# A depthwise convolution on TensorE in patches of 8 rows by 2 columns, with its filter bands loaded in groups of four steps

## The chip, the cores and the metric

The program runs on the 8 cores of one Trainium2 chip, one launch, without traffic between cores. Each core works on 4 of the 16 images. The metric is the device time of the slowest core. Engines: PE (TensorE, matrix products, weight loads shown apart as PEld), DVE (VectorE), ACT (ScalarE), POOL (GpSimd) and SP (SyncE), which issues most of the DMAs.

## The reference

Two layers over x of shape (16, 512, 64, 64), float32, each with a residual:

```python
# layer 0: g = groupnorm(x, 32 groups)
key = softmax(K_w @ g + K_b, over the 4096 pixels)       # 49 maps an image
filters = einsum('bcn,bnk->bck', g, key)                 # 512 filters of 7x7 an image
filters = conv0_w @ filters + conv0_b                    # over channels
filters = relu(layernorm(filters) * ln_w + ln_b)
filters = conv1_w @ filters + conv1_b
x = x + depthwise_conv7x7(g, filters, pad 3)
# layer 1: g = groupnorm(x); fft2; the first and last 64 rows of channels mixed by two complex weights; ifft2
x = x + real(ifft2(mixed))
```

Of layer 1 each core makes the part of its block of 64 channels, for which layer 0's result has to be complete.

## The kernel before

Four stages follow one another, each a block of its own at whose end all engines meet: *prepare* (statistics, softmax and filters of four images), *forward* (Fourier transform of the block channels), *mix* (the complex channel mixing, one product set for each of 33 rows of frequencies, with weights of 2 MB each in a ring of five) and *backward*.

The depthwise convolution of layer 0 is cut into 64 steps of 16 channels, and these steps fill the gaps of the first three stages: 36 stand in prepare, 13 in forward, 15 in mix. 16 of them are *block steps* (4 an image; their results go to y_blk in DRAM and are read back by layer 1), 48 are *rest steps* (24 for each of the images 0 and 1; their results are outputs). `order_steps` (line 84) sets which step goes where; `PE_AT`, `DVE_AT`, `ACT_AT`, `SP_AT` say at which slot of an image's 26 slots each piece of the preparation is issued; a new image begins every 19 slots.

A step is a depthwise convolution made into matrix products. The 128 partitions hold 4 channels x 8 rows (a row of every 8) x 4 copies of the image, each copy shifted by one column. The stationary matrix is a *band*: for 4 channels and 8 output rows, 32 columns wide, the filter's rows slid along the diagonal. A product has 512 columns, 8 blocks of rows by 64 columns. Seven filter columns need two groups of copies (`jq`), and the rows reach over two blocks (`s`), so that each quad of channels takes 4 products and a step 16; four quads write the four partition quarters of one PSUM bank. In the trace each product shows as two matmul records.

Around a step, in this order:
- SP loads the step's image rows into `xs[0:32]` (`load`, line 195), three steps ahead.
- POOL writes the group means into the padding (`rims`, line 213) and spreads the bands over the channel mask into `ws` (`expand`, line 228).
- ACT copies the rows shifted by one column to partitions 32 to 63 (`copy`), DVE the 64 shifted by two to 64 to 127 (`shift`).
- PE runs `products(n, 0)` and `products(n, 1)`, with preparation pieces between them; it waits for the shift, the expansion and the evacuation of step n−2.
- ACT evacuates the bank with the bias (`evacuate`, line 251), SP stores it (`store`, line 201).

The bands come from DVE, go through DRAM (`band_out`, line 461) and are read back in overlapping windows of 32 floats, 128 bytes each (`bands_in`, line 466): as soon as an image's band is stored, SP issues all of it, in 8 DMAs of 256 windows for the block channels and, for images 0 and 1, 8 more of 1,536 windows for the rest. They stay in SBUF for the whole kernel. `load_image` (line 308) reads y_blk back for the forward stage, in runs of 256 bytes. SP issues all of these in one order, and waits in it.

## Time and profile before

| | us |
|---|---|
| median of 3 runs | 1049.8 (1044.83 to 1050.56) |
| profiled execution | 1050.36 |
| its slowest core's span | 1048.4 |
| spans of the eight cores | 1010.4 to 1048.4 |
| granted TensorE clock, by core | 0.832 to 0.846 of full speed |
| PE, DVE, ACT, POOL busy | 680.5, 348.7, 271.6, 188.1 |
| DMA packets, of them under 512 B | 110193, 57440 |

Stages of the profiled core, by the instructions that begin in them: prepare from 0 to about 598 us (its first conv step at 164), forward to 734, mix to 1008, backward to the end. The busy time of an engine is the sum of its instructions, matmul ends are modelled, and an idle stretch is put down to the semaphore that came last. "issue" names idle time for which the profile shows no wait.

### The profile page before, as it was taken

To read this page: it belongs to the slowest core of one execution; us is meant where nothing else is said; L and a number is where in the kernel's file an instruction comes from. 1 tells how busy PE (TensorE), PEld (TensorE's weight loads), DVE (VectorE), ACT (ScalarE), POOL (GpSimd) and SP (SyncE) were. 2 spreads that over 40 slices of the span, in tenths; PEclk is the share of its full clock that TensorE was granted. 3 is DMA by queue.
4 is the path that set the end of the run, shared out by engine and by line. 5 is a ranking of instruction groups with operands and counts; after the bars stand their busy time and mean duration, and the time that the engine had idled before them with its cause. 6 is when DMAs were issued, how large, how long until landed. Compare 5 with 4: busy or idle time off the path is not lost. (4 is left out here: it accounts for less than half of the span.)

```text
span 1048.4 us, 18908 instructions; the slowest of 8 cores (1010.4 to 1048.4 us)
## 1 busy us (share of the span) xinstructions
PE 680.5 (65%) x8282; PEld 331.8 (32%) x8282; DVE 348.7 (33%) x662; ACT 271.6 (26%) x275; POOL 188.1 (18%) x326
## 2 busy tenths in 40 slices
PE   0076496548882838795694579387677686876754
PEld 0041351114320204231132235153443352543444
DVE  2523543425430345342013242332232222322235
ACT  0001013213313312324214246255232232231100
POOL 2000003203311212323114122142111111010000
PEclk9988677878895878798887689688888888989987
DMA  8986729791477591343686446437799998998767
GB/s 227 237 240 209 273 68 167 216 274 57 149 170 155 188 281 57 112 122 129 205 192 183 93 151 231 96 111 221 236 330 291 304 314 301 312 324 303 273 119 227
DMA packets 110193, 213.49 MB, mean 204 GB/s; under 512 B 57440, under 2 KB 71648, under 8 KB 98720
## 3 DMA queue, kind: packets, MB, share of 16 engines
q1 hardware_dynamic: 105504, 145.18, 50.1%
q10 hardware_dynamic: 4608, 67.11, 18.8%
q8 instruction: 65, 1.06, 0.4%
q14 instruction: 16, 0.13, 0.1%
HBM read 181.26 MB, written 31.00 MB: 202 GB/s over the span
## 5 line engine op out<-in xcount | busy, mean ns | idle before, releaser
L282 PE MATMUL conv_ps<-xs,ws 128*32 128x512 f32 x2048 | 287.3, 691 | 17.2 <-issue 7.2
L265 DVE COPY xs<-xs 64x2512 f32<-64x2512 f32 x64 | 96.2, 1503 | 355.3 <-ACT xs L248 354.9
L248 ACT COPY xs<-xs 32x2516 f32<-32x2516 f32 x64 | 146.4, 2288 | 235.9 <-POOL xs L226 235.3
L221 POOL TENSOR_TENSOR xs<-xs,rowrim 32x512 f32<-32x512 f32 x64 | 68.9, 1076 | 625.4 <-DMA xs<-in_x_steps 625.4
L830 PE MATMUL taps_ps<-x_t,e_t 128*64 128x512 f32 x256 | 77.2, 724 | 93.3 <-DMA x_t<-in_x_turned 65.5
L282 PEld LDWEIGHTS conv_ps<-xs,ws 128*32 128x32 f32 x2048 | 63.4, 121 | 182.3 <-issue 171.6
L238 POOL TENSOR_TENSOR ws<-bands,ch_mask 128x256 f32<-128x256 f32 x128 | 80.4, 644 | 120.3 <-DMA bands<-band 120.3
L576 DVE BATCH_NORM_STATS2 stats<-xt 128x6 f32<-128x512 f32 x128 | 77.4, 678 | 60.8 <-DMA xt<-in_x_pix 60.4
L1341 PE MATMUL m_ps<-xt,xr 128*32 128x64 f32 x3328 | 61.9, 232 | 25.4 <-issue 25.1
L257 ACT ACTIVATE stage<-conv_ps,cbias 128x512 f32<-128x512 f32 x64 | 43.9, 686 | 132.7 <-PE conv_ps L282 132.0
L1341 PEld LDWEIGHTS m_ps<-xt,xr 128*32 128x32 f32 x3328 | 56.9, 118 | 41.9 <-issue 41.8
L797 PE MATMUL turn_ps<-xt,kws 128*64 128x512 f32 x256 | 63.2, 640 | 0.0
L830 PEld LDWEIGHTS taps_ps<-x_t,e_t 128*64 128x64 f32 x256 | 18.0, 158 | 140.0 <-issue 91.7
L1253 DVE COPY xr<-xk 64x256 f32<-64x256 f32 x66 | 26.6, 403 | 95.2 <-PE m_ps L1341 94.0
L1298 ACT COPY yk<-m_ps 128x512 f32<-128x512 f32 x33 | 19.3, 586 | 149.4 <-PE m_ps L1341 149.2
L1370 PE MATMUL c_ps<-yt,gw 128*128 128x512 f32 (+1 forms) x34 | 22.4, 744 | 26.5 <-DVE yt L1271 26.5
L226 POOL COPY xs<-rim 32x108 f32<-32x108 f32 x128 | 37.7, 331 | 0.0
L797 PEld LDWEIGHTS turn_ps<-xt,kws 128*64 128x64 f32 x256 | 24.8, 147 | 34.3 <-issue 30.3
L772 PE MATMUL head_ps<-mv,group_avg 128*128 128x4 f32 x8 | 1.9, 310 | 50.2 <-DVEq L584 50.2
L1263 DVE COPY yc<-u_ps 128x256 f32<-128x256 f32 (+1 forms) x34 | 18.3, 607 | 46.3 <-PE u_ps L1353 46.2
L847 PE MATMUL tail_ps<-fil,c0w 128*128 128x49 f32 x128 | 24.5, 375 | 10.9 <-DVEq L666 10.9
L1445 PE MATMUL d_ps<-gh,zb 128*128 128x128 f32 x128 | 19.5, 321 | 15.2 <-DMA zb<-cols 15.2
(123 smaller groups left out, 519.3 us busy)
## 6 DMA issues: line engine op xcount, KB each, us to landing
xt<-in_wts ACTq DMA_DIRECT2D x22, 2048.0 KB, 12.9
xt<-in_x_pix SPq DMA_DIRECT2D x64, 512.0 KB, 10.5
x_t<-in_x_turned SPq DMA_DIRECT2D x32, 1024.0 KB, 7.6
xs<-in_x_steps SPq DMA_DIRECT2D x64, 315.0 KB, 4.4
y_rest<-stage SPq DMA_DIRECT2D x48, 256.0 KB, 4.0
wk<-in_wts ACTq DMA_DIRECT2D x6, 2048.0 KB, 10.5
xt<-in_wts SPq DMA_DIRECT2D x4, 2048.0 KB, 9.2
spec<-xh SPq DMA_DIRECT2D x2, 2112.0 KB, 7.3
```

Of the source, the lines that this page charges most:

```text
L221: self.nc.gpsimd.tensor_tensor(rows, rows, self.rowrim[0:QP, img, quads].unsqueeze(3).broadcast_to([QP, QUADS, 2, W]), ALU.add).then_inc(s ...
L226: self.nc.gpsimd.tensor_copy(cells[:, :, :, lo:lo + PAD], mean).then_inc(self.rimmed, 1)
L238: self.nc.gpsimd.tensor_tensor(self.ws[:, n % WR, :, s], win.unsqueeze(2).broadcast_to([P, QUADS, QCH, WIN // 2]), self.ch_mask[:].unsquee ...
L248: self.nc.scalar.copy(self.xs[QP:2 * QP, n % XR, :, 0:ERUN - 1], self.xs[0:QP, n % XR, :, 1:ERUN]).then_inc(self.copied, 1)
L257: self.nc.scalar.activation(self.stage[:, n % ST], self.ps[n % 2][:], ACT.Identity, bias=self.cbias[:, img, quad // QUADS:quad // QUADS + ...
L265: self.nc.vector.tensor_copy(self.xs[2 * QP:4 * QP, n % XR, :, 0:ERUN - 2], self.xs[0:2 * QP, n % XR, :, 2:ERUN]).then_inc(self.shifted, 1)
L282: ins = self.nc.tensor.matmul(self.ps[n % 2][QP * q:QP * (q + 1), :], lhs, rhs, start=s == 0 and jq == 0, stop=s == 1 and jq == JQ - 1)
L576: done(v.bn_stats(stats[:, t, k, :], xt[:, t, k * NB:(k + 1) * NB]))
L797: ins = mm(turn_ps[i % 2][TK * h:TK * h + TK, :], kws[:, t, :], xt[:, t, HALF * h + NB * i:HALF * h + NB * (i + 1)], start=t == 0, stop=t ...
L830: ins = mm(taps_ps[TK * h:TK * h + TK, :], lhs, x_t[:, n % 2, u, :], start=i == 0, stop=i == 15)
L1253: v.tensor_copy(dst, xk[part, g % 2, :, kx % KG, :].rearrange("p b (k r) -> p k r b", r=RI)).then_inc(laid, 1)
L1341: ins = mm(m_ps[kx % 2][QP * q:QP * (q + 1), FCH * m8:FCH * (m8 + 1)], xr[:, kx % 2, m, :], wk[kx % WRING][:, s, m], start=s == 0, stop=s ...
```

## The change

The patch of a product changes from 8 rows x 1 column of 4 channels to 8 rows x 2 columns of 2 channels: the 32 columns of the stationary matrix are now 2 output columns x 2 channels x 8 rows. The 4 copies of the image become 8 column positions (4 copies x 2 columns, held as even and odd columns in the partitions), so that seven filter columns and both output columns are covered at once, and `jq` goes away. A product has 256 columns, 8 blocks of rows by 32 column pairs. A step still has 16 channels, now 8 pairs in two halves of a bank, and 16 products. What follows from it:
- A pair of channels has a band of its own, so band and windows double: 754 KB an image go out and 65,536 windows of 128 bytes come back instead of 32,768.
- The bands no longer stay in SBUF. They are loaded in 16 groups of four steps into a ring of six (`load_bands`), each group with 8 DMAs of 512 windows, as SP passes the steps and as far as the bands are known. Steps are ordered in fours of one kind.
- `rims` has four operations instead of three, `evacuate` two of 256 columns instead of one of 512, each with its bias.
- y_blk is stored in halves and read back in 2 DMAs of 4,096 runs of 128 bytes an image instead of 4 of 1,024 runs of 256. Constant matrices of the transforms have their rows and columns permuted to match.

```diff
--- before.py
+++ after.py
@@ -42,33 +42,43 @@
 EROWS = 8
 KBLK = H // EROWS + 1
 WP = W + 2 * PAD
-ERUN = KBLK * WP
+JW = 2
+WB, WO = WP // JW, W // JW
+ERUN = KBLK * WB
 COPIES = 4
-JQ = 2
+JT = COPIES * JW
 QP = P // COPIES
-QCH = P // (COPIES * EROWS)
-QUADS = P // (QCH * EROWS)
-SLOTS = QCH * QUADS
+PCH = QP // (JW * EROWS)
+QUADS = P // QP
+HALVES = 2
+PAIRQ = QUADS * HALVES
+SLOTS = PCH * PAIRQ
 BAND = 3 * EROWS - 1
-QROW = COPIES * QCH * BAND * JQ
-WIN = 2 * EROWS * JQ
+PROW = JT * PCH * BAND * JW
+WIN = 2 * EROWS * JW
 BLOCK_STEPS, REST_STEPS = FCH // SLOTS, REST // SLOTS
+GSTEPS = BLOCK_STEPS
+GPAIRS = GSTEPS * PAIRQ
+BR = 6
 XR, WR, ST = 3, 4, 3
...
-FORWARD_REST = 2
...
     for s in range(READY[-1]):
         due = PREP_STEPS * sum(share[:s + 1]) / sum(share) > len(order) + 0.5
-        ready = next((x for x in (blocks, rest) if x and x[0][0] < s), None) if due else None
+        if len(order) % GSTEPS == 0:
+            group = next((x for x in (blocks, rest) if x and x[0][0] < s), None)
+        ready = group if due else None
         slots.append(len(order) if ready else None)
         if ready:
             order.append(ready.pop(0)[1])
     early = len(order)
-    order += [i for _, i in rest[:FORWARD_REST] + blocks + rest[FORWARD_REST:]]
+    while len(order) % GSTEPS:
+        order.append(group.pop(0)[1])
+    order += [i for _, i in blocks + rest]
     return order, slots, early
...
-        self.xs = sb("xs", [P, XR, QUADS, ERUN])
-        self.bands = sb("bands", [P, len(STEPS) * QUADS, WIN])
-        self.ws = sb("ws", [P, WR, QUADS, 2, QCH, WIN // 2])
-        self.ch_mask = sb("ch_mask", [P, QCH])
+        self.nc, self.x_steps, self.band, self.y_blk, self.y_rest = nc, x_steps, band, y_blk, y_rest
+        self.xs = sb("xs", [P, XR, PAIRQ, ERUN])
+        self.bands = sb("bands", [P, BR, GPAIRS, WIN])
+        self.ws = sb("ws", [P, WR, PAIRQ, 2, PCH, WIN // 2])
...
     def store(self, sp, n):
-        img, quad, at = STEPS[ORDER[n]]
-        sp.wait_ge(self.evacuated, n + 1)
-        dst = self.y_blk[img, at] if quad < BLOCK_QUADS else self.y_rest[at]
-        sp.dma_start(dst, self.stage[:, n % ST]).then_inc(self.stored[n % ST], 16)
+        img, pair, at = STEPS[ORDER[n]]
+        sp.wait_ge(self.evacuated, HALVES * (n + 1))
+        src = self.stage[:, n % ST]
+        if pair < BLOCK_PAIRS:
+            sp.dma_start(self.y_blk[img, at].rearrange("h p f -> p h f"), src.rearrange("p (h f) -> p h f", h=HALVES)
+                         ).then_inc(self.stored[n % ST], 16)
+        else:
+            sp.dma_start(self.y_rest[at], src).then_inc(self.stored[n % ST], 16)
+
+    def load_bands(self, sp, g):
+
+        img, pair, _ = STEPS[ORDER[GSTEPS * g]]
+        sp.wait_ge(self.band_stored, 16 * (img + 1))
+        if g >= BR:
+            sp.wait_ge(self.expanded, 2 * GSTEPS * (g - BR + 1))
+        for e in range(EROWS):
+            row = self.band[img, pair, JW * e:JW * e + WIN]
+            src = bass.AP(row.tensor, row.offset, [[BAND * JW, JT * PCH], [PROW, GPAIRS], [1, WIN]])
+            sp.dma_start(self.bands[e::EROWS, g % BR], src).then_inc(self.bands_in[g % BR], 16)
...
     def rims(self, pool, n):
 
-        img, quad, _ = STEPS[ORDER[n]]
+        img, pair, _ = STEPS[ORDER[n]]
+        pool.wait_ge(self.rims_set, img + 1)
+        if n:
+            pool.wait_ge(self.rimmed, RIM_OPS * n)
+        pairs = self.rim[0:QP, img, pair:pair + PAIRQ].unsqueeze(2)
+        self.nc.gpsimd.tensor_tensor(
+            self.edge[0:QP], pairs.broadcast_to([QP, PAIRQ, EDGE]),
+            self.edge_mask[0:QP].unsqueeze(1).broadcast_to([QP, PAIRQ, EDGE]), ALU.mult).then_inc(self.edged, 1)
         pool.wait_ge(self.xs_in[n % XR], 16 * (n // XR + 1))
-        pool.wait_ge(self.rims_set, 3 * img + 3)
-        cells = self.xs[0:QP, n % XR].rearrange("p q (k w) -> p q k w", w=WP)
-        quads = slice(quad, quad + QUADS)
-        rows = cells[:, :, ::KBLK - 1, PAD:PAD + W]
+        cells = self.xs[0:QP, n % XR].rearrange("p q (k w) -> p q k w", w=WB)
+        self.nc.gpsimd.tensor_copy(cells[:, :, :, ::WB - 1], pairs.unsqueeze(3).broadcast_to([QP, PAIRQ, KBLK, 2])
+                                   ).then_inc(self.rimmed, 1)
+        pool.wait_ge(self.edged, n + 1)
+        rows = cells[:, :, ::KBLK - 1, 2:WO + 1]
         self.nc.gpsimd.tensor_tensor(
-            rows, rows, self.rowrim[0:QP, img, quads].unsqueeze(3).broadcast_to([QP, QUADS, 2, W]), ALU.add
+            rows, rows, self.edge[0:QP, :, 2 * KBLK:].unsqueeze(3).broadcast_to([QP, PAIRQ, 2, WO - 1]), ALU.add
         ).then_inc(self.rimmed, 1)
-        mean = self.rim[0:QP, img, quads].unsqueeze(2).unsqueeze(3).broadcast_to([QP, QUADS, KBLK, PAD])
-        for lo in (0, PAD + W):
-            self.nc.gpsimd.tensor_copy(cells[:, :, :, lo:lo + PAD], mean).then_inc(self.rimmed, 1)
+        sides = cells[:, :, :, 1:WO + 2:WO]
+        self.nc.gpsimd.tensor_tensor(
+            sides, sides, self.edge[0:QP, :, 0:2 * KBLK].rearrange("p q (k s) -> p q k s", s=2), ALU.add
+        ).then_inc(self.rimmed, 1)
 
     def expand(self, pool, n):
 
-        img = STEPS[ORDER[n]][0]
+        g = n // GSTEPS
         if n >= WR:
             pool.wait_ge(self.step_done, n - WR + 1)
-        pool.wait_ge(self.bands_in[img][STEPS[ORDER[n]][1] >= BLOCK_QUADS], 16 * EROWS)
-        q0 = QUADS * ORDER[n]
-        for s in range(2):
-            lo = (1 - s) * EROWS * JQ
-            win = self.bands[:, q0:q0 + QUADS, lo:lo + WIN // 2]
+        pool.wait_ge(self.bands_in[g % BR], 16 * EROWS * (g // BR + 1))
+        q0 = PAIRQ * (n % GSTEPS)
+        shape = [P, PAIRQ * 2, PCH, EROWS]
+        wins = self.bands[:, g % BR, q0:q0 + PAIRQ].rearrange("p q (s e o) -> p o (q s) e", s=2, o=JW)
+        dst = self.ws[:, n % WR].rearrange("p q s c (o e) -> p o (q s) c e", o=JW)
+        for o in range(JW):
             self.nc.gpsimd.tensor_tensor(
-                self.ws[:, n % WR, :, s], win.unsqueeze(2).broadcast_to([P, QUADS, QCH, WIN // 2]),
-                self.ch_mask[:].unsqueeze(1).unsqueeze(3).broadcast_to([P, QUADS, QCH, WIN // 2]), ALU.mult
-            ).then_inc(self.expanded, 1)
+                dst[:, o], wins[:, o].unsqueeze(2).broadcast_to(shape),
+                self.ch_mask[:].unsqueeze(1).unsqueeze(3).broadcast_to(shape), ALU.mult).then_inc(self.expanded, 1)
...
     def evacuate(self, act, n):
-        img, quad, _ = STEPS[ORDER[n]]
-        act.wait_ge(self.step_done, n + 1)
+        img, pair, _ = STEPS[ORDER[n]]
         act.wait_ge(self.cbias_set, img + 1)
         if n >= ST:
             act.wait_ge(self.stored[n % ST], 16 * (n // ST))
-        self.nc.scalar.activation(self.stage[:, n % ST], self.ps[n % 2][:], ACT.Identity,
-                                  bias=self.cbias[:, img, quad // QUADS:quad // QUADS + 1]).then_inc(self.evacuated, 1)
+        act.wait_ge(self.step_done, n + 1)
+        for half in range(HALVES):
+            part = slice(NB // HALVES * half, NB // HALVES * (half + 1))
+            self.nc.scalar.activation(self.stage[:, n % ST, part], self.ps[n % 2][:, part], ACT.Identity,
+                                      bias=self.cbias[:, img, pair // PAIRQ, half:half + 1]).then_inc(self.evacuated, 1)
...
-    def products(self, pe, n, s):
-
-        if s == 0:
+    def products(self, pe, n, half):
+
+        if half == 0:
             pe.wait_ge(self.shifted, n + 1)
             pe.wait_ge(self.expanded, 2 * (n + 1))
             if n >= 2:
-                pe.wait_ge(self.evacuated, n - 1)
-        for jq in range(JQ):
+                pe.wait_ge(self.evacuated, HALVES * (n - 1))
+        part = slice(NB // HALVES * half, NB // HALVES * (half + 1))
+        for s in range(2):
             for q in range(QUADS):
-                lhs = self.ws[:, n % WR, q, s].rearrange("p c (e q) -> p (c e) q", q=JQ)[:, :, jq]
-                rhs = self.xs[:, n % XR, q, :].rearrange("p (k w) -> p k w", w=WP)[
-                    :, s:s + KBLK - 1, COPIES * jq:COPIES * jq + W]
-                ins = self.nc.tensor.matmul(self.ps[n % 2][QP * q:QP * (q + 1), :], lhs, rhs,
-                                            start=s == 0 and jq == 0, stop=s == 1 and jq == JQ - 1)
-        if s == 1:
+                pair = QUADS * half + q
+                lhs = self.ws[:, n % WR, pair, 1 - s].rearrange("p c w -> p (c w)")
+                rhs = self.xs[:, n % XR, pair].rearrange("p (k w) -> p k w", w=WB)[:, s:s + KBLK - 1, 0:WO]
+                ins = self.nc.tensor.matmul(self.ps[n % 2][QP * q:QP * (q + 1), part], lhs, rhs, start=s == 0, stop=s == 1)
+        if half:
             ins.then_inc(self.step_done, 1)
...
-        src = self.y_blk[i].rearrange("s p f -> (s p f)").rearrange("(n t h w) -> t h n w", t=T, h=H, w=W)
-        for t in range(T):
-            sp.dma_start(self.img[H * (i % 2):H * (i % 2 + 1), i // 2, GN_CH * t:GN_CH * (t + 1)], src[t]
+        src = self.y_blk[i].rearrange("s b p f -> (s b p f)").rearrange("(c o h w) -> o h c w", o=JW, h=H, w=WO)
+        for o in range(JW):
+            sp.dma_start(self.img[H * (i % 2):H * (i % 2 + 1), i // 2, :, WO * o:WO * (o + 1)], src[o]
                          ).then_inc(self.img_in[i // 2], 16)
...
-                sp.wait_ge(band_stored, 16 * (b + 1))
-                sp.sem_inc(sp_passed, 1)
-                parts = [(0, BLOCK_QUADS, FIRST[b])]
-                if b < OWN:
-                    parts.append((2 * BLOCK_QUADS, QUADN - 2 * BLOCK_QUADS, FIRST[b] + BLOCK_STEPS))
-                for part, (lo, nq, first) in enumerate(parts):
-                    for e in range(EROWS):
-                        row = band[b, lo, JQ * e:JQ * e + WIN]
-                        src = bass.AP(row.tensor, row.offset, [[BAND * JQ, P // EROWS], [QROW, nq], [1, WIN]])
-                        sp.dma_start(conv.bands[e::EROWS, QUADS * first:QUADS * first + nq, :], src
-                                     ).then_inc(conv.bands_in[b][part], 16)
+                known[0] = b
+
+            def next_bands(done):
+                last = next((i for i, k in enumerate(ORDER) if STEPS[k][0] > known[0]), NSTEP) // GSTEPS - 1
+                conv.upto("bands", min(last, (done + 1) // GSTEPS + BR - 1), lambda g: conv.load_bands(sp, g))
...
                     conv.store(sp, n)
+                    done[0] = n
+                next_bands(done[0])
...
                 for n in steps_at(*place):
                     conv.upto("load", n + XR, lambda m: conv.load(sp, m))
                     conv.store(sp, n)
+                    conv.upto("bands", (n + 1) // GSTEPS + BR - 1, lambda g: conv.load_bands(sp, g))
                     if n + 1 == BLOCK_DONE[-1]:
                         spectral.load_image(sp, conv, IMGS - 1)
```

Where the order moves, as the program has it. The end of prepare and the start of forward on SP; a row is a line of the kernel, the tile written and read, its shape and how many follow one another. Before:

```order
L464 DMA band<-bandw 128x736
L199 DMA xs<-in_x_steps 32x2520
L205 DMA y_rest<-stage 128x512
L477 DMA bands<-band 16x16x32 x8
L313 DMA xt<-y_blk 64x16x64 x4
L199 DMA xs<-in_x_steps 32x2520
L205 DMA y_rest<-stage 128x512
L319 UNCONDITIONAL_BRANCH
L934 UNCONDITIONAL_BRANCH
L937 DMA half_avg<-in_half_avg 128x128
```

After:

```order
L504 DMA band<-bandw 128x1472
L215 DMA xs<-in_x_steps 32x2520
L225 DMA y_rest<-stage 128x512
L355 DMA xt<-y_blk 64x64x32 x2
L215 DMA xs<-in_x_steps 32x2520
L225 DMA y_rest<-stage 128x512
L236 DMA bands<-band 16x32x32 x48
L361 UNCONDITIONAL_BRANCH
L975 UNCONDITIONAL_BRANCH
L978 DMA half_avg<-in_half_avg 128x128
```

The band loads of image 3 stood ahead of the read-back of image 2 and were 8; now 48 stand behind the last step's store, and the block's end (the branch) behind them.

The steps in forward up to the read-back of image 3, on SP. Before:

```order
L306 DMA wk<-in_wts 128x4096
L199 DMA xs<-in_x_steps 32x2520
L205 DMA y_rest<-stage 128x512
L199 DMA xs<-in_x_steps 32x2520
L205 DMA y_rest<-stage 128x512
L199 DMA xs<-in_x_steps 32x2520
L205 DMA y_blk<-stage 128x512
L306 DMA xt<-in_wts 128x4096
L199 DMA xs<-in_x_steps 32x2520
L205 DMA y_blk<-stage 128x512
```

After:

```order
L348 DMA wk<-in_wts 128x4096
L215 DMA xs<-in_x_steps 32x2520
L222 DMA y_blk<-stage 128x2x256
L215 DMA xs<-in_x_steps 32x2520
L222 DMA y_blk<-stage 128x2x256
L215 DMA xs<-in_x_steps 32x2520
L222 DMA y_blk<-stage 128x2x256
L348 DMA xt<-in_wts 128x4096
L215 DMA xs<-in_x_steps 32x2520
L222 DMA y_blk<-stage 128x2x256
L236 DMA bands<-band 16x32x32 x8
L355 DMA xt<-y_blk 64x64x32 x2
```

The block steps of image 3 are now the stage's first four (steps 36 to 39) instead of its third to sixth (38 to 41), and one more group of bands stands ahead of the read-back.

## Rows read from the trace of the kernel before

**Rows 1.** The page: busy time of each engine, its share of the span, instructions.

```profile
PE 680.5 (65%) x8282; PEld 331.8 (32%) x8282; DVE 348.7 (33%) x662; ACT 271.6 (26%) x275; POOL 188.1 (18%) x326
```

**Rows 2.** Stretches: from:to, length, busy us of engines, granted clock, DMA share, GB/s.

```profile
243.00:320.00 77.00, 59.28 (x380) 25.66 (x377) 35.24 (x85) 25.50 (x20) 19.64 (x35) 0.86 0.50 125
302.00:321.40 19.40, 11.38 (x70) 3.59 (x70) 6.27 (x6) 8.07 (x6) 3.76 (x7) 0.85 0.97 152
341.00:408.00 67.00, 43.78 (x262) 12.19 (x262) 25.49 (x37) 18.36 (x15) 16.20 (x27) 0.86 0.67 205
408.00:487.00 79.00, 65.02 (x410) 27.07 (x411) 34.69 (x82) 27.35 (x23) 20.47 (x35) 0.81 0.29 87
533.00:598.00 65.00, 41.66 (x274) 20.15 (x270) 18.92 (x46) 22.20 (x16) 18.68 (x35) 0.77 0.69 167
598.00:734.00 136.00, 94.17 (x1100) 50.03 (x1100) 44.82 (x68) 63.03 (x83) 39.88 (x70) 0.83 0.56 162
734.00:1008.00 274.00, 194.98 (x4914) 114.40 (x4910) 71.81 (x129) 66.78 (x77) 31.60 (x60) 0.88 0.88 288
```

**Rows 3.** The same for line 282 alone: PE and weight loads.

```profile
156.00:598.00 442.00, 159.79 (x1152) 35.04 (x1152) 0.81 0.59 162
243.00:320.00 77.00, 29.88 (x212) 6.32 (x208) 0.86 0.50 125
408.00:487.00 79.00, 34.40 (x240) 7.14 (x240) 0.81 0.29 87
533.00:598.00 65.00, 27.90 (x196) 6.49 (x192) 0.77 0.69 167
598.00:734.00 136.00, 55.18 (x448) 13.90 (x448) 0.83 0.56 162
734.00:1008.00 274.00, 72.34 (x452) 14.50 (x448) 0.88 0.88 288
```

**Rows 4.** The page: groups, busy us, mean ns of one | idle before, releaser.

```profile
L282 PE MATMUL conv_ps<-xs,ws 128*32 128x512 f32 x2048 | 287.3, 691 | 17.2 <-issue 7.2
...
L221 POOL TENSOR_TENSOR xs<-xs,rowrim 32x512 f32<-32x512 f32 x64 | 68.9, 1076 | 625.4 <-DMA xs<-in_x_steps 625.4
...
L257 ACT ACTIVATE stage<-conv_ps,cbias 128x512 f32<-128x512 f32 x64 | 43.9, 686 | 132.7 <-PE conv_ps L282 132.0
```

**Rows 5.** Order of time on PE: start, length, what, records.

```profile
296.65 1.93 PE L282 MATMUL conv_ps<-xs,ws 128*32 128x512 f32 x16
...
769.41 2.08 PE L1341 MATMUL m_ps<-xt,xr 128*32 128x64 f32 x128
```

**Rows 6.** In order of time: SyncE's issues, forward on DVE and PE.

```profile
302.01 19.25 SPq L477 DMA_DIRECT2D bands<-band  x16
...
588.09 5.18 SPq L477 DMA_DIRECT2D bands<-band  x8
593.43 5.26 SPq L313 DMA_DIRECT2D xt<-y_blk  x4
...
601.57 4.84 DVE L995 BATCH_NORM_STATS2 st<-xt 128x6 f32<-128x512 f32 x8 [5.59 <-PEq L319]
...
607.18 0.56 PE L1078 MATMUL s_ps<-mv,half_avg 128*128 128x4 f32 x2 [16.44 <-DVEq L1001]
...
673.29 0.59 PE L1078 MATMUL s_ps<-mv,half_avg 128*128 128x4 f32 x2 [17.47 <-DVEq L1001]
```

**Rows 7.** Mix: copies on ACT, and the page's row of weight loads.

```profile
766.10 0.59 ACT L1304 COPY zt<-c_ps 128x512 f32<-128x512 f32 x1 [3.61 <-PE c_ps L1370]
...
970.90 0.59 ACT L1304 COPY zt<-c_ps 128x512 f32<-128x512 f32 x1 [2.20 <-PE c_ps L1370]
...
983.95 0.59 ACT L1304 COPY zt<-c_ps 128x512 f32<-128x512 f32 x1 [2.20 <-PE c_ps L1370]
...
995.21 0.59 ACT L1304 COPY zt<-c_ps 128x512 f32<-128x512 f32 x1 [0.45 <-PE c_ps L1370]
...
xt<-in_wts ACTq DMA_DIRECT2D x22, 2048.0 KB, 12.9
```

164 lines of the change are left out of this document (91 added, 73 removed).

## The prediction

> **What bounds the kernel now.** I read the page first, then the busy time of each stage, the conv's share of each stage, SyncE's issues in order of time, and last the pace of the mix stage.
>
> The profiled core spans 1048.4 us; the execution took 1050.4, 0.6 over the median of 1049.8, and the sum is made against 1050.4. PE is busy 65%, and no other engine over a third [rows 1]. That is a mean over stages, and the stages differ [rows 2]:
> - In the prepare stage after the first conv step (156 to 598 us) stretches of two kinds alternate. In 243 to 320, 408 to 487 and 533 to 598 PE works for 166 of 221 us, mostly filling its own queue. In the others (341 to 408 stands for them) the pixel and turned images come in; PE works 44 of 67 us and waits for them.
> - In the forward stage PE works 94 of 136 us. Two holes are large: 16.44 us at 607.18, where everyone waits until SyncE has left the prepare block, and 17.47 us at 673.29, where the statistics wait for the last image read back from DRAM [rows 6].
> - In the mix stage PE works 195 of 274 us and the DMA engines are busy 0.88 of the time.
>
> The conv takes 287.3 us of PE [rows 4]: 159.8 in prepare, of which 92.2 in the three stretches where PE is the path, 55.2 in forward, 72.3 in mix [rows 3].
>
> **What the products cost.** Eight products stand as 16 matmul records. With 512 columns they take 1.93 us at the full clock, with 64 columns 128 records take 2.08 us, so 16 take 0.26 [rows 5]. Straight between: 0.26 + (1.93 − 0.26) × 192/448 = 0.98 us for 256 columns, half. The number of products and weight loads stays (16 in a step, now two groups of eight). The mean step, at the clock it gets, goes from 287.3/64 = 4.49 us to about 2.27. Bounds: 64-column pieces from below (0.26), no gain from above; I take 0.98, since one row at either side gives a line. PE loses 141 us of busy time. Where that lands:
> - *Prepare.* Half of 92.2 is 46; DVE's norm chain and the softmax chain show through when the filler is thinner, so I pass 0.75 of it: 35. Half of the other 67.6 is 34; it lies beside image loads, and I pass 0.45: 15. Together −50 (bounds −20 to −75).
> - *Forward.* The pieces stand one behind the other on PE. Six steps precede the hole at 673; they would only widen it, but image 3's block steps are now 36 to 39 instead of 38 to 41 of the order, so its read-back starts two steps earlier. Both move together: −12. The seven steps behind it give 7 × 1.9 = −13. Sum −25 (bounds −12 to −37).
> - *Mix.* Pairs with conv steps come every (970.90 − 766.10)/12 = 17.07 us, one without every 11.26 [rows 7]. A conv step's 72.3/15 = 4.8 us is thus all on the path, and half of it over 14 pairs would give −34. But the DMA engines are busy at 0.88 over the stage [rows 2], and the same bytes would have to come in 14% less time. Weights land 12.9 us after their issue [rows 7], four products (34 us) ahead of need, so the ring can lend about 21 us. I take −22 (bounds −8 to −34).
>
> **What the bands cost.** A 128-byte run is one packet. Before: 32,768 of them, in 16 DMAs of 256 runs for images 0 and 1 (and 16 for 2 and 3) and 16 of 1,536. After: 128 DMAs of 512 runs, 65,536 packets. On SyncE eight of 256 runs took 5.18 us (0.65 each) and 16 of both kinds 19.25 us [rows 6], so one of 1,536 about (19.25 − 5.18)/8 = 1.76. By line one of 512 takes 0.65 + 1.11 × 256/1280 = 0.87; from below 0.65. I take 0.8. By place in the order:
> - *End of prepare.* Groups 9 to 14 are issued in one go behind the last step's store: 48 DMAs, 38 us, where 8 took 5.2. SyncE was already the last to leave the block: it is still issuing at 598.7, and DVE starts only at 601.57, released by the sequencers' barrier [rows 6]. Behind it on SyncE stand the forward stage's constants and its loads, and every engine waits. Nothing covers it: +33 (bounds +26 to +36).
> - *Image 2's read-back* stands ahead of it: 8,192 runs of 128 bytes instead of 4,096 of 256, which took 5.26 us of issue [rows 6]. With the packets as the price, it doubles at most: +4.5 (0 to +5.3). Images 0 and 1 lie inside the stage: +2 (0 to +10).
> - *Inside prepare.* Group loads of 24, 32 and 16 DMAs stand where 16, 16 and 8 stood: 19, 26 and 13 us against 19.3, 19.3 and 5.2. Step loads queue behind them, and POOL, ACT and PE behind those. Of 14 us more I pass half: +7 (−3 to +14).
>
> Where bands are loaded now, in 302 to 321, the DMA engines are busy at 0.97 and move 152 GB/s, against 288 in mix at 0.88 [rows 2]: small packets fill the engines with little data. The Trainium skill (DMA: Bandwidth & Descriptors, Specifications) says the same as a rule, that a transfer below 512 bytes is read, modified and written and misses the full rate; it speaks against a change that doubles the 128-byte runs. If the engines alone set the pace, 24,576 packets would take 24,576/14,336 × 19.25 = 33 us at the end of prepare [rows 6]; with the issue price it is 38. The two are close, and I stay with the issue price.
>
> **The small parts.** POOL's rim work goes from an addition of 512 elements a partition (1076 ns) [rows 4] and two copies of 108 to operations of 160, 144, 496 and 144, the first of them ahead of the wait for the load. Behind the load stand 784 elements instead of 728, about 0.1 us by that row, and one operation's start. It is hidden unless a step is waited for, then 64 × 0.1 = 6 at most. ACT evacuates in two halves: one took 686 ns for 512 columns [rows 4], the pair costs between 686 and 1372; I take 0.9, +14 us on an engine at 25%, of which PE sees nothing, as it waits only for the evacuation two steps back. On DVE the band is written by 4 copies instead of 7. The three together: 0 (−2 to +8). The order otherwise puts block and rest steps in fours, which moves no work between stages: 36, 13 and 15 steps as before.
>
> Sum: −50 − 25 − 22 + 33 + 4.5 + 2 + 7 = −50.5; 1050.4 − 50.5 = 1000 us (its own range 970 to 1030).
>
> **The rivals.**
> - *A, the path is PE's everywhere.* The whole 141 us of conv time comes off less what a step in a gather stretch hides. For: in mix a pair without conv is shorter by the full conv time. Against: where images are loaded PE idles a third of the time [rows 2]. −75 − 37 − 34 + 46.5 = −99.5: 951 us.
> - *B, the freed time turns into waits.* The step's loop (load, rims, copy, shift) and the images set prepare, the DMA engines the mix, and with PE emptier its granted clock sinks: in 734 to 1008 it is 0.88 with PE busy 71%, in 533 to 598 0.77 at 64% [rows 2]. The lower bounds and a little, −27 − 18 − 12 + 46.5 = −10.5: 1040 us.
> - *C, SyncE becomes the bound: slower.* If one DMA of 512 runs costs as much as one of 1,536 (1.76 us), the end of prepare costs 48 × 1.76 − 5 = +79, the three group loads inside 72 × 1.76 − 44 = +83, of which 0.75 counts: 62. With the gains as forecast, −97 + 79 + 62 + 6.5 = +50: 1101 us. It ends up slower from 1.3 us per DMA on. For: the queue is one for loads, stores and bands. Against: 0.65 with 256 runs. That the change does not do what it says, products of 256 columns taking the time of 512, would end there too: 0 + 46.5, 1097 us; the two records of [rows 5] speak against it.
>
> **How the numbers follow.** Forecast 0.50, A 0.22, B 0.16, C 0.12. 0.5% is what a measurement of this kernel can tell from no change. Of B's 0.16, 0.07 are faster, 0.06 the same and 0.03 slower; of C's 0.12, which stands for every price over 1.2 us, 0.01 is the same. So faster 0.79, same 0.07, slower 0.14. The range from 945 to 1052 takes in the forecast, most of A and of B, and leaves out C and the lowest third of A.
>
> **What would show it.** Right: conv matmuls near 140 to 150 us in the page; eight products near 1.0 us at the full clock; 48 band issues over 35 to 40 us with every other engine idle before the forward stage; pairs in mix every 15 to 15.5 us; the hole before the second statistics shorter than 10 us. Wrong: a product group over 1.5 us; band issues over 1.2 us each (C); pairs still at 17 us (B); prepare ending before 560 us in spite of the 48 issues (A).

## The result and the profile after

The changed kernel takes 1083.3 us (median, 1080.3 to 1086.1), the kernel before, on the same chip, 1048.9. The ratio is 1.033 [1.029, 1.038]: slower by 34 us, where 1000 us and 50 us faster were forecast. 1083.3 lies above the range of 945 to 1052.

The profiled core spans 1083.9 us. First the page's busy times, clock and DMA lines, then the groups (busy us, mean ns of one, idle before them):

```profile
PE 597.1 (55%) x8290; PEld 352.9 (33%) x8290; DVE 353.7 (33%) x646; ACT 279.6 (26%) x339; POOL 237.6 (22%) x390
...
DMA packets 162547, 219.23 MB, mean 202 GB/s; under 512 B 107744, under 2 KB 126048, under 8 KB 151072
...
L325 PE MATMUL conv_ps<-xs,ws 128*32 128x256 f32 x2048 | 172.1, 473 | 49.0 <-issue 20.5
...
bands<-band SPq DMA_DIRECT2D x128, 64.0 KB, 3.2
```

PE lost 83 us of busy time against [rows 1], and the kernel got slower: the busiest engine did less, and the end came later. The conv fell from 287.3 us [rows 4] to 172.1. That is 60% and not half, for two reasons: at the full clock 16 records go from 1.93 to 1.07 us (below), which is 0.55, and the granted clock fell from 0.832–0.846 before to 0.761–0.769 now, by core. The rest of PE's work rose with the lower clock, from 680.5 − 287.3 = 393.2 to 597.1 − 172.1 = 425.0 us.

SyncE's issues in order of time: the band loads inside the prepare stage, then its end, up to the first load behind the meeting of all engines:

```profile
161.56 23.48 SPq L236 DMA_DIRECT2D bands<-band  x24
...
306.65 32.42 SPq L236 DMA_DIRECT2D bands<-band  x32
...
466.94 10.68 SPq L236 DMA_DIRECT2D bands<-band  x16
...
587.83 5.23 SPq L355 DMA_DIRECT2D xt<-y_blk  x2
593.11 3.87 SPq L215 DMA_DIRECT2D xs<-in_x_steps  x1
597.02 0.42 SPq L225 DMA_DIRECT2D y_rest<-stage  x1
597.55 33.53 SPq L236 DMA_DIRECT2D bands<-band  x48
631.73 0.34 SPq L978 DMA_DIRECT2D half_avg<-in_half_avg  x1
```

The clump of 48 band loads is there as forecast, at 0.70 us each. SyncE reaches it at 597.0, in the kernel before it issued the last store of the stage at 600.7: up to that point halving the products and the bands' costs together gained 4 us. One of those costs is seen here. The groups inside prepare took 23.5, 32.4 and 10.7 us, up to 1.0 us a DMA; in the kernel before, the same loads took 18.6, 19.3 and 6.1 us.

In the forward stage the second statistics now begin like this, on SyncE, POOL, DVE and PE, and below it the same instruction of DVE in the kernel before:

```profile
674.63 6.15 SPq L236 DMA_DIRECT2D bands<-band  x8
680.89 3.76 SPq L355 DMA_DIRECT2D xt<-y_blk  x2
684.69 4.86 SPq L215 DMA_DIRECT2D xs<-in_x_steps  x1
...
693.54 0.33 POOL L256 COPY xs<-rim 32x144 f32<-32x144 f32 x1 [12.45 <-DMA xs<-in_x_steps]
...
697.69 1.46 DVE L307 COPY xs<-xs 64x2504 f32<-64x2504 f32 x1 [14.35 <-ACT xs L288]
...
706.76 4.84 DVE L1036 BATCH_NORM_STATS2 st<-xt 128x6 f32<-128x512 f32 x8
...
712.29 0.59 PE L1119 MATMUL s_ps<-mv,half_avg 128*128 128x4 f32 x2 [22.35 <-DVEq L1042]
```

```profile
667.76 4.84 DVE L995 BATCH_NORM_STATS2 st<-xt 128x6 f32<-128x512 f32 x8 [4.34 <-DMA xt<-y_blk]
```

PE's hole before these statistics is 22.4 us, where it was 17.5 [rows 6] and less than 10 was forecast. Before, DVE waited for the image read back. Now it comes to the statistics straight from the shifts of two steps, and those were late because a step's load stood behind a group of bands and the read-back on SyncE.

The mix stage, evacuations of the last product of a pair, first and last of 13:

```profile
798.44 0.58 ACT L1346 COPY zt<-c_ps 128x512 f32<-128x512 f32 x1 [2.20 <-PE c_ps L1412]
...
1008.14 0.58 ACT L1346 COPY zt<-c_ps 128x512 f32<-128x512 f32 x1 [3.15 <-PE c_ps L1412]
```

(1008.14 − 798.44)/12 = 17.48 us a pair, against 17.07 [rows 7]. Inside such pairs, PE in order of time:

```profile
893.82 0.66 PE L1405 MATMUL t_ps<-ident,yc 128*128 128x128 f32 x4
894.41 0.43 PE L1383 MATMUL m_ps<-xt,xr 128*32 128x64 f32 x16
899.55 3.21 PE L1383 MATMUL m_ps<-xt,xr 128*32 128x64 f32 x112 [4.72 <-issue]
904.53 2.07 PE L1412 MATMUL c_ps<-yt,gw 128*128 128x512 f32 x2 [1.76 <-DVE yt L1313]
906.54 1.94 PE L325 MATMUL conv_ps<-xs,ws 128*32 128x256 f32 x16
...
914.36 1.07 PE L325 MATMUL conv_ps<-xs,ws 128*32 128x256 f32 x16
915.36 0.66 PE L1405 MATMUL t_ps<-ident,yc 128*128 128x128 f32 x4
```

The change does what it says: 16 records of 256 columns take 1.07 us at the full clock (granted clock 1.00 from 914.3 to 915.5) and 1.94 at half of it (0.50 from 906.5 to 908.5), where 512 columns took 1.93 at the full clock [rows 5]. What the products gave up in mix, PE now idles: here 4.72 us in the middle of a group of products, with no wait that the profile shows.

Length of each stage, as a mean over the eight cores (prepare: to DVE's first forward statistic; forward 1: to the second statistics; forward 2: to DVE's first fill of `xr`; mix: to the first addition of the backward stage):

| kernel | prepare | forward 1 | forward 2 | mix | ratio of the whole |
|---|---|---|---|---|---|
| before | 591 | 68 | 60 | 288 | 1 |
| after | 624 | 76 | 57 | 285 | 1.033 |
| e1, before, products halved | 577 | 66 | 56 | 291 | 0.981 |
| e2, after, products of 512 | 646 | 80 | 60 | 288 | 1.064 |
| e3, bands in long runs | 607 | 75 | 58 | 288 | 1.019 |
| e4, groups one at a time | 598 | 92 | 58 | 288 | 1.026 |
| e5, before, half the transfers | 537 | 66 | 59 | 248 | 0.908 |
| e6, e5 and products halved | 521 | 63 | 54 | 242 | 0.872 |
| e7, e4 with only one ahead | 600 | 81 | 62 | 300 | 1.030 |
| e8, e7 and four step images | 566 | 71 | 57 | 294 | 0.972 |
| e9, e8 with products of 512 | 578 | 75 | 61 | 291 | 0.998 |
| e10, before, half as many products | 573 | 67 | 57 | 286 | 0.974 |
| e11, e8, loads three ahead | 573 | 82 | 61 | 293 | 1.000 |
| e12, before, loads two ahead | 706 | 95 | 77 | 325 | 1.184 |
| e13, before, four step images | 542 | 66 | 56 | 286 | 0.936 |
| e14, before, products of 64 | 561 | 66 | 56 | 286 | 0.954 |
| e15, e7 and five step images | 560 | 59 | 63 | 296 | 0.960 |
| e16, after, four step images | 581 | 66 | 52 | 282 | 0.964 |

(The executions profiled for e9, e13 and e14 ran with one die at a lower clock than the other, so their stages are upper bounds. A hundredth of the ratio is 10.5 us.)

### The profile page after: what moved, and what is told of

Its sections match the earlier page's. It is cut to its first block and busy times, and to the rows that moved or that the text cites. A ratio compares the mean times of both kernels' runs of the same rounds, so it can differ in the third digit from the quotient of the medians.

```text
span 1083.9 us, 19114 instructions; the slowest of 8 cores (1062.1 to 1083.9 us)
## 1 busy us (share of the span) xinstructions
PE 597.1 (55%) x8290; PEld 352.9 (33%) x8290; DVE 353.7 (33%) x646; ACT 279.6 (26%) x339; POOL 237.6 (22%) x390
## 2 busy tenths in 40 slices
DMA packets 162547, 219.23 MB, mean 202 GB/s; under 512 B 107744, under 2 KB 126048, under 8 KB 151072
## 5 line engine op out<-in xcount | busy, mean ns | idle before, releaser
L307 DVE COPY xs<-xs 64x2504 f32<-64x2504 f32 x64 | 100.5, 1573 | 374.4 <-ACT xs L288 374.0
L288 ACT COPY xs<-xs 32x2512 f32<-32x2512 f32 x64 | 146.0, 2284 | 251.0 <-POOL xs L264 250.4
L325 PE MATMUL conv_ps<-xs,ws 128*32 128x256 f32 x2048 | 172.1, 473 | 49.0 <-issue 20.5
L871 PE MATMUL taps_ps<-x_t,e_t 128*64 128x512 f32 x256 | 85.4, 790 | 82.9 <-DMA x_t<-in_x_turned 71.4
L256 POOL COPY xs<-rim 32x144 f32<-32x144 f32 x64 | 24.1, 376 | 477.2 <-DMA xs<-in_x_steps 477.2
L279 POOL TENSOR_TENSOR ws<-bands,ch_mask 128x256 f32<-128x256 f32 x128 | 86.6, 692 | 142.6 <-DMA bands<-band 142.6
L299 ACT ACTIVATE stage<-conv_ps,cbias 128x256 f32<-128x256 f32 x128 | 53.6, 469 | 117.0 <-PE conv_ps L325 116.2
L260 POOL TENSOR_TENSOR xs<-xs,edge 32x496 f32<-32x496 f32 x64 | 65.7, 1026 | 0.0
L1340 ACT COPY yk<-m_ps 128x512 f32<-128x512 f32 x33 | 19.3, 585 | 141.7 <-PE m_ps L1383 141.6
L251 POOL TENSOR_TENSOR edge<-rim,edge_mask 32x160 f32<-32x160 f32 x64 | 28.9, 451 | 114.0 <-POOLq L361 61.5
L838 PEld LDWEIGHTS turn_ps<-xt,kws 128*64 128x64 f32 x256 | 26.3, 158 | 35.5 <-issue 29.7
L264 POOL TENSOR_TENSOR xs<-xs,edge 32x144 f32<-32x144 f32 x64 | 35.3, 552 | 0.0
```

Of the source, the lines that this page charges most:

```text
L251: self.nc.gpsimd.tensor_tensor(self.edge[0:QP], pairs.broadcast_to([QP, PAIRQ, EDGE]), self.edge_mask[0:QP].unsqueeze(1).broadcast_to([QP, ...
L260: self.nc.gpsimd.tensor_tensor(rows, rows, self.edge[0:QP, :, 2 * KBLK:].unsqueeze(3).broadcast_to([QP, PAIRQ, 2, WO - 1]), ALU.add).then_ ...
L264: self.nc.gpsimd.tensor_tensor(sides, sides, self.edge[0:QP, :, 0:2 * KBLK].rearrange("p q (k s) -> p q k s", s=2), ALU.add).then_inc(self ...
L279: self.nc.gpsimd.tensor_tensor(dst[:, o], wins[:, o].unsqueeze(2).broadcast_to(shape), self.ch_mask[:].unsqueeze(1).unsqueeze(3).broadcast ...
L288: self.nc.scalar.copy(self.xs[QP:2 * QP, n % XR, :, 0:ERUN - 1], self.xs[0:QP, n % XR, :, 1:ERUN]).then_inc(self.copied, 1)
L299: self.nc.scalar.activation(self.stage[:, n % ST, part], self.ps[n % 2][:, part], ACT.Identity, bias=self.cbias[:, img, pair // PAIRQ, hal ...
```

## The experiments

**First: what is each half of the change worth?** Two theories stood at the start: that the gain is there and the band loads eat it, or that the products' time was never on the path.

e1, the kernel before:

```diff
-                    :, s:s + KBLK - 1, COPIES * jq:COPIES * jq + W]
+                    :, s:s + (KBLK - 1) // 2, COPIES * jq:COPIES * jq + W]
```

> The kernel before with conv products of 256 columns instead of 512: the second half of the row blocks is not computed, the evacuation reads the first half twice. Same instructions, DMAs, order. Theory S (the conv's PE time is hardly on the path in any stage; step loads, SyncE's order and instruction supply are): within 10 us of before, 1040 to 1050, and mix pairs still about 17 us apart. Theory C (the forecast's gain was real and the band loads ate it): 950 to 985, mix pairs near 15.

Measured: 1029.0 us, ratio 0.981 [0.973, 0.988]. That lies outside both theories, nearer the second of the two above (S). The halved product alone, with all that comes with it, is worth 20 us: 14 in prepare, 6 in forward, nothing in mix. Its clock, 0.768 to 0.785, is already near that of the changed kernel, and the rest of PE's work takes 424.8 us for 393.2, so the 20 us are net of a slower rest. The hole before the second statistics grew here too, from 17.5 to 21.0 us.

e2, the changed kernel, with both halves of a bank written by every product:

```diff
-                rhs = self.xs[:, n % XR, pair].rearrange("p (k w) -> p k w", w=WB)[:, s:s + KBLK - 1, 0:WO]
-                ins = self.nc.tensor.matmul(self.ps[n % 2][QP * q:QP * (q + 1), part], lhs, rhs, start=s == 0, stop=s == 1)
+                rhs = self.xs[:, n % XR, pair].rearrange("p (k w) -> p k w", w=WB)[:, s:s + KBLK - 1, 0:WO].unsqueeze(1).broadcast_to([P, HALVES, KBLK - 1, WO])
+                ins = self.nc.tensor.matmul(self.ps[n % 2][QP * q:QP * (q + 1), :], lhs, rhs, start=s == 0, stop=s == 1)
```

> The changed kernel with every conv product 512 columns wide again (the 256 columns streamed twice, so both halves of a bank are overwritten by the second): all costs of the change without its gain on PE. Theory S: 1085 to 1100, little above the changed kernel's 1083. Theory C: 1083 plus the 90 to 100 us forecast as gain, 1150 or more.

Measured: 1117.4 us, 1.064 [1.058, 1.071]. Again between the theories, nearer S. Halving is worth 0.031, 33 us, in the changed kernel. Together with e1: the rest of the change costs 1.033 − 0.981 = 0.052, 55 us.

e3, the changed kernel, each DMA of the bands reads 4 KB in one run for each partition instead of 32 windows (the filters are not the right ones):

```diff
-            src = bass.AP(row.tensor, row.offset, [[BAND * JW, JT * PCH], [PROW, GPAIRS], [1, WIN]])
+            src = bass.AP(row.tensor, row.offset, [[GPAIRS * WIN, JT * PCH], [1, GPAIRS * WIN]])
```

> The changed kernel with the same 128 band DMAs of 64 KB, but each partition's 4 KB read from one contiguous run (the windows are not the right ones). Packets of 128 bytes fall from 65,536 to none in the bands, the issues stay. Packets as the cause: the 48 issues at the end of prepare shrink from 33.5 us, and the time falls 25 to 45 us, to 1040 to 1058. Issue on SyncE as the cause (0.65 us each whatever the size): 1075 to 1083.

Measured: 1070.1 us, 1.019 [1.014, 1.025]. That lies between the two expectations: the packets of 128 bytes cost 0.014, 15 us, where 25 to 45 were expected if they were the whole cause. SyncE's clump hardly changes:

```profile
580.20 29.72 SPq L236 DMA_DIRECT2D bands<-band  x48
```

0.62 us each with 16 runs, 0.70 with 512. At this place the price is nearly the DMA's own, not its runs'.

e4, the changed kernel, at most one group a step, and image 3 read back ahead of the group beside it:

```diff
-                conv.upto("bands", min(last, (done + 1) // GSTEPS + BR - 1), lambda g: conv.load_bands(sp, g))
+                conv.upto("bands", min(last, (done + 1) // GSTEPS + BR - 1, conv.next["bands"]), lambda g: conv.load_bands(sp, g))
```

> The changed kernel, whole computation, with at most one band group (8 DMAs) issued at a slot or a forward step, and image 3's read-back ahead of the group there: the same band DMAs, not in one clump of 48 at the end of prepare. If the clump costs what it holds the barrier, 5 of 6 groups' 28 us come off, less what they delay in forward: 1055 to 1065. If the loads cost the same wherever they stand: 1080.

Measured: 1076.7 us, 1.026 [1.018, 1.034]. That is nearer to the 1080 expected if the loads cost the same wherever they stand. Prepare ends 26 us earlier, and forward 1 takes back 16: the groups stand there between steps, at 5.4 to 8.5 us each. Of SyncE's issues around image 3's read-back:

```profile
652.23 5.40 SPq L236 DMA_DIRECT2D bands<-band  x8
...
671.02 3.97 SPq L355 DMA_DIRECT2D xt<-y_blk  x2
675.09 8.51 SPq L236 DMA_DIRECT2D bands<-band  x8
```

**Second: what covers the conv?** Theories: the transfers (T), or the step's own loop and PE's stalls (L). e5 halves the transfers of the kernel before, e6 the products too:

```diff
-        eng.dma_start(self.weights[kx % WRING], self.wts[kx]).then_inc(self.w_in[kx % WRING], 16)
+        size = HW if kx == 2 else HW // 2
+        eng.dma_start(self.weights[kx % WRING][:, 0:size], self.wts[kx][:, 0:size]).then_inc(self.w_in[kx % WRING], 16)
...
+                    end = NB * (j + 1) if b == 0 else NB * j + NB // 2
...
+                size = C if n < 2 else C // 2
```

> The kernel before with thinner transfers: all mix weights but one move only half of their bytes, the pixel images 1 to 3 half of their columns, the turned images behind the first two half of theirs; the rest of the data is stale, so the output isn't the reference's. Issues, waits and the whole convolution stay. Theory T (transfers cover the convolution: the mix pairs with conv steps end with the weights, the prepare stage with the images): mix pairs fall from 17.1 to about 15 us and prepare by 15 us or more; 1000 us or less. Theory L (the step's own loop of load, rims, copy and shift, and PE's own stalls, hold the path): mix pairs stay within 0.5 us of 17.1, prepare within 5 us; 1035 to 1050.

> The kernel before with products of 256 columns (half of the row blocks is not computed) and the same thinner transfers. Against the kernel with the thinner transfers alone this gives the worth of half the convolution where the DMA engines are not full. Theory T: that worth is now 60 to 90 us, 25 to 35 of it in the mix stage, where it was about 0 with full transfers; about 920 us. Theory L: it stays at 20 to 30 us over the whole kernel, and mix pairs stay above 16 us; about 1010 us.

Measured: e5 956.5 us, 0.908 [0.900, 0.916]; e6 918.2 us, 0.872 [0.867, 0.877]. T's first half holds: with 213 MB cut to 152 the kernel is 97 us faster, 40 of it in mix (288 to 248), where the path is therefore a transfer's. T's second half falls: where the DMA engines are not full (0.70 in mix), halving the conv is worth 0.036, 37 us, and of these 5 in mix. So in mix the conv is not what comes next either, and full DMA engines are not what hid it there: with them at 0.70 it is still worth only 5 us.

e7, e4 with one group of lookahead:

```diff
+LOOK = 1
...
-                    conv.upto("bands", min((n + 1) // GSTEPS + BR - 1, conv.next["bands"]), lambda g: conv.load_bands(sp, g))
+                    conv.upto("bands", min((n + 1) // GSTEPS + LOOK, conv.next["bands"]), lambda g: conv.load_bands(sp, g))
```

> The changed kernel with the full computation, but SyncE issues a group of bands (8 DMAs) only one group of steps ahead and never more than one group at a time, and image 3 is read back before a group that stands beside it. Theory P (the 48 issues behind the last step of prepare cost 33 us because they stand in one clump in front of a meeting of all engines): that end goes from 33.5 to about 5 us, the forward stage stays below 80 us up to its second statistics; 1050 to 1060 us. Rival N (the number of small packets and of issues costs wherever they stand, each group stalls the step behind it by its 5 us): the time only moves, 1070 to 1080 us.

Measured: 1084.0 us, 1.030 [1.023, 1.038]. The clump's 24 us in prepare come back in forward and mix (+4, +5 and +15). Rival N holds, and its 1070 to 1080 were even too low: moving the groups gains nothing. Two of them now stand in the mix stage, where the changed kernel has none, and SyncE is held four to five times as long by each as at the end of prepare:

```profile
792.09 20.89 SPq L237 DMA_DIRECT2D bands<-band  x8
...
872.62 27.36 SPq L237 DMA_DIRECT2D bands<-band  x8
```

So e7 moves loads to a dearer place, and it doesn't show what a clump by itself costs.

e8, e7 with `XR = 4` (and `BR = 4` for the room):

```diff
-BR = 6
+BR = 4
-XR, WR, ST = 3, 4, 3
+XR, WR, ST = 4, 4, 3
```

> The same with a step image ring of four buffers instead of three (and a band ring of four groups for the room), so that each step image is loaded one step earlier. Theory L (load, rims, copy and shift of a step, with three buffers, are what the halved products now wait for in prepare and forward): prepare and forward lose 15 to 30 us together against the version with three. Rival D (SyncE's order and the image transfers hold the stage, the loop has room): within 5 us of the version with three.

Measured: 1024.5 us, 0.972 [0.966, 0.978]: 0.059 better than e7, 62 us, 34 of it in prepare, and 47 in prepare and forward together, where theory L asked for 15 to 30. What the fourth image does is seen in ACT's waits from 160 to 560 us, in e7 and in e8 (us in total, times, longest):

```profile
ACT xs L289 <- POOL xs L265: 200.8, 27, 44.3
ACT stage L300 <- PE conv_ps L326: 81.8, 17, 10.3
```

```profile
ACT stage L300 <- PE conv_ps L326: 156.2, 25, 25.1
ACT xs L289 <- POOL xs L265: 103.1, 11, 42.5
```

With three images ACT stands 201 us in front of copies of a step image that is not there yet, and everything queued behind those copies stands too. Most of that idle time is still there with four, only elsewhere: in both kernels the two waits add up to some 260 to 280 us. ACT now stands mostly in front of the evacuation, for products.

**Third: does the loop hide the conv, and what in the loop matters?**

e9 is e8 with products of 512 columns, the edit of e2.

> The version with four step images (e8), but every product has 512 columns, the two halves of a bank written by repeating columns (the results of the convolution are not the reference's). With three step images the halving was worth 34 us in the changed kernel. Theory L (the ring of three step images kept the halved products from paying: ACT and DVE stood behind copies of an image not yet there): with four it is worth 55 us or more, so this kernel takes 1080 or more. Rival W (half of the conv time is worth some 34 us whatever the ring): 1055 to 1063 us.

Measured: 1042.4 us, 0.998 [0.994, 1.002]. Halving is worth 0.026, 28 us, against 33 with three images. Theory L's second half falls: the short ring is not what kept the halved products from paying. The ring and the product's length are two gains side by side; neither hides the other.

e10, the kernel before with half as many products:

```diff
-        for jq in range(JQ):
+        for jq in range(1):
```

> The kernel before with only one of the two groups of filter columns (jq = 0): 8 products of 512 columns a step instead of 16; the other filter columns are left out. The conv's matmul time is halved as in e1, but PE also has 1,024 products and 1,024 weight loads less to fetch. Theory I (PE is short of instructions in the mix: its stalls inside products without a wait grew when products got shorter): the mix stage loses 15 us or more against e1, the whole is 1005 us or less. Rival T (only the matmul time counts): as e1, 1024 to 1034 us, mix within 5 us of 290.

Measured: 1020.3 us, 0.974 [0.967, 0.981]. Against e1 0.007, some 7 us, with intervals that overlap; mix 286 against 291. Theory I asked for 15 there, so a shortage of instructions is at most a small part of PE's stalls.

e11, e8 with the load issued one step later; e12, the same edit in the kernel before, with its three images:

```diff
-                    conv.upto("load", n + XR, lambda m: conv.load(sp, m))
+                    conv.upto("load", n + XR - 1, lambda m: conv.load(sp, m))
```

> As e8, but at each step SyncE loads the image three steps ahead instead of four, as before; with four buffers this load waits for no step that is under way. Theory E (what pays is that the image is there one step earlier): the gain against e7 falls to less than half, 1055 to 1080 us. Rival Q (what pays is that SyncE no longer waits for the products of the step in front of its other loads): 1020 to 1035 us.

> The kernel before with its three step images, but SyncE loads only two steps ahead, and so waits for no step under way. Theory E: the image comes later for POOL, ACT and DVE, whose other work stands behind the copies: prepare and forward 25 us or more longer, 1075 or more. Rival Q: SyncE's turned and pixel images come earlier, 1020 to 1045 us. Nothing changes (1045 to 1060 us) if the ring has room in this kernel.

Measured: e11 1047.8 us, 1.000 [0.996, 1.005]; e12 1240.9 us, 1.184 [1.176, 1.193]. Of the fourth image's 0.059, half (0.029) goes when the load comes one step later; between the two theories, nearer E. e12 is the plainest answer of all: one step less of lead costs the kernel before 193 us, with the same instructions on every engine. ACT's waits in it, 160 to 660 us:

```profile
ACT xs L248 <- POOL xs L226: 364.1, 33, 28.7
```

ACT copies the image of step n+2 in the slot of step n (`COPY_AHEAD = 2`), so a load issued in that same slot is always late.

**Fourth: the same ring in the kernel before, and the end of the conv's slope.**

e13, the whole of the kernel before with four step images. They don't fit beside bands kept for all 64 steps, so those of image 1's last 16 steps are loaded in forward over used ones:

```diff
-XR, WR, ST = 3, 4, 3
+XR, WR, ST = 4, 4, 3
+TAIL = 16
...
+    def load_tail(self, sp):
+        sp.wait_ge(self.expanded, 2 * (1 + max(ORDER.index(k) for k in range(TAIL))))
...
+                    if n == TAIL_AT:
+                        conv.load_tail(sp)
```

> The kernel before, whole, with products of 512 columns, but with four step images instead of three. The room comes from the bands: those of image 1's last 16 steps are loaded in the forward stage, in 8 DMAs, over the bands of steps that are done. Theory R (the ring of three holds the path in this kernel as in the changed one): 55 to 70 us faster than before, 980 to 995 us, prepare 25 us or more shorter. Rival C (only the changed kernel was short of the fourth image, since its bands took SyncE's time): 1040 to 1055 us.

Measured: 993.2 us, 0.936 [0.923, 0.949]: 67 us faster than the kernel before and the fastest whole kernel of the study, with products of 512 columns. Theory R holds. The later loads also take some 6 us of SyncE's issues out of prepare (16 DMAs in 13.4 us for the 19.3 of [rows 6]), so not all of prepare's 49 us need be the ring's. ACT's waits from 160 to 560 us, of the kernel before and of e13, core 0 in both:

```profile
ACT xs L248 <- POOL xs L226: 184.8, 26, 29.5
ACT stage L257 <- PE conv_ps L282: 102.2, 19, 9.4
```

```profile
ACT stage L277 <- PE conv_ps L302: 173.1, 31, 17.5
ACT xs L268 <- POOL xs L243: 64.0, 10, 28.5
```

What that did to PE in the kernel before, the two waits for `e_t` in the prepare stage, 27 us together, of the 49 by which prepare is shorter; e13 has none:

```profile
195.77 3.68 PE L830 MATMUL taps_ps<-x_t,e_t 128*64 128x512 f32 x8 [11.34 <-ACT e_t L540]
...
340.88 3.68 PE L830 MATMUL taps_ps<-x_t,e_t 128*64 128x512 f32 x8 [15.96 <-ACT e_t L540]
```

e14, the kernel before with products of 64 columns, the edit of e1 with 8 for 2.

> The kernel before with products of 64 columns (seven of eight row blocks are not computed); issues, waits and the number of products stay. Theory O (the conv's time on PE is mostly off the path): beyond the 20 to 26 us of products of 256 columns nothing more is gained than 15 us, 1005 to 1035 us, although PE is busy some 100 us less. Rival M (at half length the lower clock hid the gain, PE being the path underneath): 985 us or less.

Measured: 1010.9 us, 0.954 [0.946, 0.962]. From 512 columns to 256 the kernel gained 0.019, from 256 to 64 another 0.026, with the conv's matmuls at 64.2 us. Theory O's range holds, rival M's 985 or less is not reached, but the second step gave 28 us where O allowed 15. Some 223 us less of conv give back 48, and mix does not move (286). Not all of the 223 are time set free, though: the granted clock fell further, to 0.735 to 0.741 on cores 4 to 7, and on core 4 the rest of PE's work takes 505.2 − 62.9 = 442.3 us, where it took 393.2 before. PE is busy some 175 us less, and 48 of these reach the end. Page of e14:

```profile
L283 PE MATMUL conv_ps<-xs,ws 128*32 128x64 f32 x2048 | 64.2, 269 | 32.5 <-issue 19.5
```

e15 is e7 with `XR = 5` and `BR = 3`; e16 is the changed kernel with its own order of band loads, `XR = 4` and `BR = 5`.

> The changed kernel as in e8 with five step images and a band ring of three groups. If the fourth image gave all that a longer ring can give: 1015 to 1030 us, as e8. If the step loop is still short: another 10 us or more off, 1010 or less. The copies and shifts stay two steps ahead, so I expect the first.

> The changed kernel with SyncE's own order of band loads (groups as soon as their bands are known), four step images and a band ring of five groups. e8 differs from it only in the order of the band loads. If the clump at the end of prepare still costs its 33 us less what e4 and e7 lost in forward: 1030 to 1045 us. If the longer ring alone makes the gain: within 7 us of e8, 1018 to 1031 us.

Measured: e15 1018.5 us, 0.960 [0.950, 0.971]; e16 1022.1 us, 0.964 [0.955, 0.973]. A fifth image adds at most 0.011 and the intervals meet. e16 keeps the clump (40 DMAs now, in 30.1 us) and is as fast as e8, which spreads it: prepare is 15 us longer, forward 1 and 2 and mix together 22 shorter, 12 of them in mix, where e8 has two groups of bands at 21 and 24 us and e16 none. The changed kernel with one more step image is thus 0.069, 72 us, faster than as it was made, with nothing done to the band loads.

## Why the prediction was wrong

**What held.** The product did halve (1.07 us for the 0.98 of the forecast). The costs together came out near the forecast's size: e1 and the changed kernel stand 0.052 apart, 55 us, for 33 + 4.5 + 2 + 7 = 46.5. Most of it, 47 us, is in prepare. Its terms are less even. The clump took 33.5 us for the 38 of the forecast, 0.70 us a DMA and not 0.8, and 28 more than the 5.2 before. The read-back of image 2 took no longer than before (5.23 us for 5.26), and only the load behind it 2 us more (3.87 for 1.91): some 2 for 4.5. Those of images 0 and 1 took 19.9 us for 16.1: 4 for 2. The groups inside prepare took 66.6 us, 22.6 more than the 44.0 of the kernel before, where the forecast counted 14 more and passed half of them on. That the total came so near is partly luck. Neither of the two other places tried for the loads saved much: e4 and e7 take the clump away and gain 0.007 or less.

Of the two prices that the forecast weighed for the clump, 33 us by the packets' pace on the DMA engines and 38 by the issues, the first hit the number. But with long runs (e3) the same 48 DMAs still take 29.7 us, so at the end of prepare the issues set most of it. The packets do cost, 15 us over the kernel. The rule of the Trainium skill (DMA: Bandwidth & Descriptors, Specifications) that transfers below 512 bytes miss the full rate agrees with that in direction; it was not what decided this case.

**The step that failed** is the first of the sum, "where PE's 141 us land": −50 in prepare, −25 in forward, −22 in mix. e1 shows that part alone: −14, −6 and 0. That is 77 of the 84 us between forecast and result, the costs are the rest. Four readings went wrong.

*Prepare.* "PE is the path" in the three stretches was read from its busy share, 166 of 221 us [rows 2]. A share of 0.75 says that PE works there, not that the end waits for it. The pass-through of 0.75 had no row under it. Two rows of the page of before that the prediction did not use show a loop that holds the stage (idle before the group on the right):

```profile
L265 DVE COPY xs<-xs 64x2512 f32<-64x2512 f32 x64 | 96.2, 1503 | 355.3 <-ACT xs L248 354.9
L248 ACT COPY xs<-xs 32x2516 f32<-32x2516 f32 x64 | 146.4, 2288 | 235.9 <-POOL xs L226 235.3
```

Idle time of an engine at 26% looks harmless. It isn't when the engine works in order: behind ACT's 64 copies stand the pieces of the softmax chain for which PE waits, and behind DVE's shifts the norm chain. The loop is load, rims, copy, shift, products, and back to the load, which waits for the products three steps ago. Shorter products shorten one link of it by some 2 us a step (287.3/64/2), 80 us over 36 steps if each counted in full, and 14 came off. What a deeper ring gives (e8, e13: 62 and 67 us) and what a shallower lead costs (e12: 193 us) is what measures this loop. But e9 says that the loop is not all of the answer: with four images halving is worth 28 us and not more. What else takes up the freed time in prepare was not isolated.

*Forward.* The hole before the second statistics was to shrink with an earlier read-back. It grew, from 17.5 to 22.4 us. With shorter pieces PE is at the hole sooner (21.0 in e1), and in the changed kernel the statistics no longer wait for the image but stand behind DVE's late shifts.

*Mix.* That a pair without a conv step is shorter by more than the conv's time (11.26 against 17.07 us) [rows 7] was taken to put the conv on the path. The record has a plainer difference. That pair stands behind the last load of weights, so that the DMA engines are less busy in it (the last issue of weights; then, with the columns of [rows 2], the stretch of the pairs with conv and that of the one without):

```profile
968.12 0.33 ACTq L306 DMA_DIRECT2D wk<-in_wts  x1
```

```profile
766.00:971.00 205.00, 149.85 (x3629) 84.58 (x3632) 54.86 (x95) 54.53 (x60) 26.36 (x50) 0.88 0.95 309
984.00:995.00 11.00, 6.83 (x270) 5.26 (x262) 2.48 (x5) 1.71 (x3) 0.00 (x0) 1.00 0.59 244
```

With a DMA share of 0.59 against 0.95 and a clock of 1.00 against 0.88 it can't be compared with the others. With the conv at 64 columns the stage is 286 us, with half the weight bytes 248. The DMA share, 0.88 over the stage [rows 2] and 0.95 over the pairs with conv, was the sign of the bound, and a ring of weights can't lend where every pair needs its 4 MB. The forecast saw the share and discounted 34 to 22; the answer was 0. Nor is it the only bound: with the DMA engines at 0.7 halving the conv gains only 5 us there (e6 against e5).

*The clock.* The sum put it at nothing, and rival B had it: with PE emptier its granted clock sinks. The other matmuls took 425.0 us for 393.2, so 32 of the 115 us that the conv gave up went to the rest of PE's work. How much of these 32 the end of the kernel felt, no run separates.

**The rivals.** B was nearest, "the freed time turns into waits", and its sign came, pairs in mix at 17 us. Each of its reasons is at work in the runs (the step loop, the DMA engines in mix, the clock), though e9 and e6 show that the short ring did not hide the conv in prepare, nor the full DMA engines alone in mix. Its size was wrong: it kept −27 − 18 − 12 of the gains, and −14 − 6 + 0 is what e1 gives; with its own +46.5 that is 1050.4 − 20 + 46.5 = 1077, against 1083 measured. The lower bounds of the forecast's terms were no lower bounds. C ended on the right side for a wrong reason: SyncE's DMAs took 0.70 to 1.0 us in the changed kernel, below the 1.3 from which C counts. A was excluded by e1.

**What stays open.** What takes up the time that the halved products free, with four images in prepare (e9) and with light transfers in mix (e6), is not shown; e1 and e14 show only that little of it reaches the end, with a clock that sinks at the same time. Why half of the fourth image's gain is kept when the load comes a step later but without a wait (e11) was not taken apart between SyncE's order and the image's lead. What PE's stalls without a named wait are in the mix is open too: e10 gives instructions at most a small part, and PE is busier in mix with lighter transfers (176 us of 230 in e5, 195 of 274 before [rows 2]), but no run shows how the one makes the other.

## What to carry to other kernels

Before a shorter operation on the busiest engine is priced, ask for a row that shows the end waiting for it; a busy share, even 75% in a stretch, is not one, and the cheap test is to make the operation much shorter with the rest kept (e14) and see what the whole does. Read the rest of the engine's busy time in the same run, as a lower clock can hide part of the answer. Read the idle time before the in-order copies of the *other* engines: where they stand for a buffer's load and something on the path is queued behind them, one more buffer (here 10 KB a partition) can be worth more, as here, than half of the busiest engine's largest item. A change that frees room can be worth most for what fits into it.

## What the runs showed of the hardware

- With less work on PE the granted clock of all its work fell: 0.832 to 0.846 before, 0.768 to 0.785 in e1 with the other matmuls 8% longer, 0.735 to 0.741 in e14 (cores 4 to 7) with the others 12% longer. e12 shows it with products of 512 columns, where PE merely waits more: 0.781 to 0.797, PE busy 57% of the span for 65%.
- At the end of prepare a DMA of 128-byte windows took SyncE 0.70 us with 512 runs and 0.62 with 16 long ones; the single plain loads right behind them took 0.34 to 0.43. The same DMA of 512 runs took up to 1.0 us inside prepare and 2.6 to 3.4 in the mix stage of e7 and e8, where the DMA engines are nearly full: the price of an issue depends on where it stands. The packets themselves, 63,488 fewer in e3 (162,547 to 99,059), were worth 15 us over the kernel.
- The mix stage, at 288 GB/s and a DMA share of 0.88 before [rows 2], kept within 285 to 291 us over products of 512, 256 and 64 columns (before, after, e1, e2, e14); fewer bytes made it 248 (e5), loads of the step image issued later 325 (e12), two groups of bands in it 294 to 300 (e8, e7).
